# Expert phase of a two-layer attention and mixture-of-experts kernel: a new expert table read with one load, and gate/up and down further behind their tile's transposes

**Profiler page.** The page is one execution under the profiler, slowest core; times in us unless marked ns, Lnnn a source line. Parts: engine busy times, 40 slices in busy tenths (PEclk is TensorE's granted clock), DMA queues, the critical chain, the costliest instruction groups (busy, mean ns, idle before and its releaser), DMA issues.

```text
span 3384.7 us, 53365 instructions
## 1 busy us (share of the span) xinstructions
PE 2691.7 (80%) x15200; PEld 2037.1 (60%) x15201; DVE 1776.4 (52%) x5704; ACT 1492.8 (44%) x3972; POOL 1015.5 (30%) x1126
## 2 busy tenths in 40 slices
PE   7999999999994777777768999999999994777500
PEld 5666666666673666666655666666666763666400
DVE  4666667667664333333335666666666663333333
ACT  4655556555552222222225566566565561222100
POOL 2343343333333300000004434434434334000276
PEclk9999999999997998999989999999999997999755
DMA  4111111111113333333334222222222134333355
GB/s 158 54 56 48 57 54 48 59 49 51 56 51 71 127 115 102 111 110 107 114 99 143 70 68 74 69 66 76 68 63 79 63 64 94 107 116 105 115 178 172
DMA packets 202629, 294.70 MB, mean 87 GB/s; under 512 B 29910, under 2 KB 151002, under 8 KB 202076
## 3 DMA queue, kind: packets, MB, share of 16 engines
q1 hardware_dynamic: 159756, 185.09, 17.0%
q0 software_dynamic: 38224, 104.91, 10.2%
q10 hardware_dynamic: 4608, 4.20, 0.8%
HBM read 157.75 MB, written 136.34 MB: 87 GB/s over the span
## 4 chain that ended last, share of the span: by engine, by line
PE 49%; DVE 16%; issue 14%; ACT 11%; POOL 6%; DMA 3%; SPq 0%; DVEq 0%; POOLq 0%; ACTq 0%
PE ps L1309 12%; ACT W L649 9%; PE ps L1317 6%; PE ps L1143 6%; PE ps L1160 5%; PE ps L1301 4%; DVE mx L811 3%; POOL xsort L486 3%; PE ps L1185 3%; PE ps L1124 2%; PE ps L1174 2%; POOL ygath L519 2%; PE ps L1242 2%; PE ps L1322 1%; PE ps L1128 1%
## 5 line engine op out<-in xcount | busy, mean ns | idle before, releaser
L649 ACT ACTIVATE W<-ps,nmx 128x120 f32<-128x120 f32 x2048 | 539.4, 402 | 200.8 <-DVE nmx L814 200.6
L1160 PE MATMUL ps<-KB,Q 128*128 128x480 f32 x1024 | 456.9, 579 | 52.7 <-ACT W L649 48.4
L1309 PE MATMUL ps<-wgu,ygath 128*128 x1664 | 475.8, 412 | 4.5 <-issue 4.5
L1052 DVE TENSOR_TENSOR ygath<-ygath,ps 128x128 f32<-128x128 f32 x416 | 119.5, 287 | 684.2 <-ACT ygath L712 684.2
L486 POOL DMA_INDIRECT xsort<-xn,xidx x384 | 375.3, 977 | 243.8 <-DVE xidx L1002 133.5
L519 POOL DMA_INDIRECT ygath<-ysort,yidx x400 | 388.7, 972 | 154.8 <-issue 94.0
L1301 PE MATMUL ps<-cst,ygath 128*128 128x128 f32 x832 | 178.0, 298 | 276.3 <-issue 214.1
L707 ACT ACTIVATE ygath<-ps 128x256 f32<-128x256 f32 x416 | 159.4, 383 | 539.2 <-PE ps L1301 539.0
L811 DVE TENSOR_REDUCE mx<-ps 128x8 f32<-128x960 f32 x256 | 295.6, 1155 | 177.2 <-PE ps L1160 176.3
L528 POOL TENSOR_TENSOR rstd<-ve,cst 128x2 f32<-128x2 f32 x128 | 91.0, 711 | 911.4 <-DVE ve L769 909.2
L1160 PEld LDWEIGHTS ps<-KB,Q 128*128 128x128 f32 x1024 | 181.6, 189 | 261.0 <-issue 129.2
(11 more groups left out here) (153 smaller groups left out, 4211.3 us busy)
## 6 DMA issues: line engine op xcount, KB each, us to landing
ygath<-xsort SPq DMA_DIRECT2D x416, 128.0 KB, 2.0
ysort<-ygath SPq DMA_DIRECT2D x208, 256.0 KB, 2.3
based<-XO SPq DMA_DIRECT2D x64, 256.0 KB, 2.0
XL<-in_x SPq DMA_DIRECT2D x32, 256.0 KB
wgu<-in_wgu SPq DMA_DIRECT2D x2, 4096.0 KB, 14.4
XL<-based SPq DMA_DIRECT2D x32, 256.0 KB
X<-based SPq DMA_DIRECT2D x32, 256.0 KB
out_x<-X SPq DMA_DIRECT2D x32, 256.0 KB, 2.3
```

What stands on the lines that cost most here:

```text
L649: ins = e.activation(prob[s][i][:, t, j, :], ps[:, sbank(s, i) + t, j * LK:(j + 1) * LK], ACT.Exp, bias=nmx[s][:, i, t, j:j + 1], scale=SCALE)
L1160: mm = e.matmul(ps[:, sbank(s, i) + t, 0:G * LK], Q[s][:, i, t * P:(t + 1) * P], KB[s][:, i, :, :].rearrange("p j k -> p (j k)"), start=Tr ...
L1309: mm = e.matmul(ps[:, 2 + h, 0:2 * F], xtT[h][:, c, :], wgu[:, bass.ds(x * (DC * 2 * F) + c * 2 * F, 2 * F)], start=(c == 0), stop=(c == D ...
```

**Starting point.**

- median of 3 runs: 3399.73 us
- lowest and highest of them: 3392.16 and 3405.9 us
- the profiled execution, first to last instruction: 3384.7 us
- PE busy: 2691.7 us, 80% of it
- DVE, ACT, POOL busy: 52%, 44%, 30%
- mean granted clock of TensorE: 0.929

**Reference program.**

```python
x = x + L0_xattn(layernorm(x), ctx)          # 16 heads
x = x + L0_ffn(layernorm(x))                 # 16 experts, 4 for each token
x = x + L1_xattn(layernorm(x), ctx, mask)
x = x + L1_ffn(layernorm(x))                 # 16 experts, 2 for each token

def ffn(x):                                  # x: 8192 tokens of 256
    cw = weights of the chosen experts, by a router
    routed = sum over e of (silu(x @ Wg[e]) * (x @ Wu[e])) @ Wd[e] * cw[:, e]
    return routed + (silu(x @ Sg) * (x @ Su)) @ Sd
```

**Change tried.** The table is split. `row_tab` holds the starting rows as before. `exp_tab` holds for each four of tiles eight words in a row: the experts of the four tiles that GU works on in this four (two behind), and of those that D works on (four behind). PE reads the eight with one load. In PE's step GU now belongs to tile n - 2, D to n - 4, T to n, HT to n - 3, in that order, so GU and D come ahead of T. ACT and DVE follow: Silu of n - 2 ahead of the x copy of n; product of n - 2, y copy of n - 4, hT copy of n - 3. The tail has four steps instead of three. SP fills the tables with four DMAs instead of two.

```diff
-        tab = sb("tab", [1, 2, NTMAX + 3], I32)
+        row_tab = sb("row_tab", [1, NTMAX + 4], I32)
+        exp_tab = sb("exp_tab", [1, (NTMAX // 4 + 1) * 8], I32)
...
-            four(t0 + last, False, 3)
+            four(t0 + last, False, 4)
...
-                for k in range(2):
-                    e.dma_start(tab[:, k, 3 * k:3 * k + NTMAX], tabd[L][k:k + 1, :]).then_inc(tb_ld, 16)
-                e.wait_ge(tb_ld, 32 * (L + 1))
+                fours = exp_tab[:].rearrange("o (w c) -> o w c", c=8)
+                n = NT[L]
+                e.dma_start(row_tab[:, 0:NTMAX], tabd[L][0:1, :]).then_inc(tb_ld, 16)
+                for c, ago in ((0, 2), (4, 4)):
+                    e.dma_start(fours[:, 1:n // 4 + 1, c:c + 4],
+                                tabd[L][1:2, 4 - ago:4 - ago + n].rearrange("o (w r) -> o w r", r=4)
+                                ).then_inc(tb_ld, 16)
+                e.dma_start(fours[:, 0, 2:4], tabd[L][1:2, 0:2]).then_inc(tb_ld, 16)
+                e.wait_ge(tb_ld, 64 * (L + 1))
...
-                    e.load(row_regs, tab[0:1, 0, bass.ds(n, 4)])
+                    e.load(row_regs, row_tab[0:1, bass.ds(n, 4)])
@@ ACT, expert_phase, step @@
+                    if not (edge and (n < 2 or n > NT[L] + 1)):
+                        _, h, c = tile(2, r, w, c2)
+                        e.wait_ge(eGU[h], c)
+                        e.activation(hg[h], ps[:, 2 + h, 0:F], ACT.Silu).then_inc(eG[h], 1)
                     if not (edge and n >= NT[L]):
...
-                    if not (edge and (n < 1 or n > NT[L])):
-                        _, h, c = tile(1, r, w, c2)
-                        e.wait_ge(eGU[h], c)
-                        e.activation(hg[h], ps[:, 2 + h, 0:F], ACT.Silu).then_inc(eG[h], 1)
...
-            e.memset(tab[:], 0)
+            e.memset(exp_tab[:], 0)
@@ DVE, expert_phase, step: product, y copy, hT copy @@
-                        _, h, c = tile(1, r, w, c2)
+                        _, h, c = tile(2, r, w, c2)
...
-                        q, h, c = tile(3, r, w, c2)
+                        q, h, c = tile(4, r, w, c2)
...
-                        if q % 2 == 0 and not (edge and n < 7 and L == 0):
-                            e.wait_ge(yst[q // 2], (w if r == 3 else w - 1) * 16)
+                        if q % 2 == 0 and not (edge and n < 8 and L == 0):
+                            e.wait_ge(yst[q // 2], (w - 1) * 16)
...
-                        _, h, c = tile(2, r, w, c2)
+                        _, h, c = tile(3, r, w, c2)
@@ PE, expert_phase @@
-                def experts(n, regs):
-                    e.load(regs, tab[0:1, 1, bass.ds(n, 4)])
-                    return [e.snap(x, min_val=0, max_val=E - 1) for x in regs]
                 def tile_experts_of(n, k):
-                    return experts(n + 2, expert_regs[k][0]), experts(n, expert_regs[k][1])
+                    e.load(expert_regs[k], exp_tab[0:1, bass.ds(n * 2, 8)])
+                    x = [e.snap(x, min_val=0, max_val=E - 1) for x in expert_regs[k]]
+                    return x[0:4], x[4:8]
...
-                    if not (edge and n >= NT[L]):
-                        e.wait_ge(xl[r], 16 * w + 16)
...
-                    if not (edge and (n < 1 or n > NT[L])):
-                        _, h, k = tile(1, r, w, c2)
+                    if not (edge and (n < 2 or n > NT[L] + 1)):
+                        _, h, k = tile(2, r, w, c2)
...
-                    if not (edge and n < 3):
-                        _, h, k = tile(3, r, w, c2)
+                    if not (edge and n < 4):
+                        _, h, k = tile(4, r, w, c2)
...
-                    if not (edge and (n < 2 or n > NT[L] + 1)):
-                        _, h, k = tile(2, r, w, c2)
+                    if not (edge and n >= NT[L]):
+                        e.wait_ge(xl[r], 16 * w + 16)
...
+                    if not (edge and (n < 3 or n > NT[L] + 2)):
+                        _, h, k = tile(3, r, w, c2)
...
```

More of the change, by code:

```diff
@@ L1095, in _ @@
         def _(e):
-            expert_regs = [[[e.alloc_register(f"expert{k}{x}{r}") for r in range(4)] for x in range(2)]
-                           for k in range(2)]
+            expert_regs = [[e.alloc_register(f"expert{k}{r}") for r in range(8)] for k in range(2)]
             def attention_phase(L):
@@ L1318, in step @@
                                  start=True, stop=True).then_inc(eD[h], 1)
-                    if not (edge and (n < 2 or n > NT[L] + 1)):
-                        _, h, k = tile(2, r, w, c2)
+                    if not (edge and n >= NT[L]):
+                        e.wait_ge(xl[r], 16 * w + 16)
+                        for c in range(DC):
+                            mm = e.transpose(ps[:, r % 2, c * P:(c + 1) * P],
+                                             xt[r][:, c * P:(c + 1) * P], ident)
+                        mm.then_inc(eT_ps[r % 2], 1)
+                    if not (edge and (n < 3 or n > NT[L] + 2)):
+                        _, h, k = tile(3, r, w, c2)
                         e.wait_ge(eH[h], k)
```

**Effect.** Faster: a run takes 7.7% less time than it did.

The changed kernel takes 3137.86 us (median of 4 runs, 3132.83 to 3140.24) against 3399.44 of the kernel before (4 runs): a ratio of 0.9234, 95% interval 0.921 to 0.9257.

A forecast was written before the change was run, and what follows sets the result against it. PE's own register loads were taken to stall the expert loops and lower the clock; 50 passes from 19.2 to 14.2 us save 250, phase ends 1, so span 3384.7 becomes 3134, plus 15.0 is 3149, said as 3150 us; range 3115 to 3235.

The forecast's parts named there:

- The low clock is left with 1.7 us a pass: Expert loops: of a 19.2 us pass, 13.0 is work, 4.5 stalls, and the rest is PE at low clock.
- two idle stretches (4.5 us): PE's stalls at a pass's head and before its third step, about 2.26 us each.
- f + 2a = 0.54: Estimated us for the new eight-word load: fixed f = 0.07 plus a = 0.23 for each of two aligned groups.
- one load for two: At each of 100 loop stalls, one load with its arithmetic and spacing goes, saving 1.25 us.
- priced by the word: Rival: eight words cost 2.0 us, so each stall gains only about 0.2 us; 3378 us, chance 0.08.
- In an undisturbed step nothing is gained: The new order saves nothing in a PE step without a stall, already PE's own 1.62 us.
- -0.22 + 0.25 at a stall: New order: T as cover during the load saves 0.22 us; register operations and copies ahead of GU give back 0.25.
- About 0.85 at the head and 0.3 in the middle, 1.1: Predicted us left of a pass's two PE stalls after the change, down from 4.5.
- The sum of -1.7 a stall: Predicted us change of each PE loop stall: -1.25 - 0.46 - 0.22 + 0.25.
- I expect its 1.7 us to go as well: Expert loops: with shorter stalls the low clock's 1.7 us a pass was to vanish.
- 3197 us is in the same band as 3210 to 3235: Rivals sharing chance 0.12: one load still priced 1.01 us (3197), or low clock stays after the head's stall (3210 to 3235).
- 15.0 above that span: Gap between the run median 3399.7 and the profiled span 3384.7, added to the 3134 us span forecast to give 3149.

The follow-up runs named there:

- order-only kernel: The changed kernel's new order, but with the old table and its two unaligned loads of four words: 3320.96 us, ratio 0.977 to the kernel before.
- both later versions (3084 and 3087 us): Two one-edit variants of the changed kernel: D following T by five tiles, 3084.15 us; both loads of a pass moved ahead of D's wait, 3087.5 us.

**Why the prediction was right, point by point.**

**The bound.** Right: PE's own stream and not another engine set the expert loops' pace. Only the split of the pass was off. "The low clock is left with 1.7 us a pass" was a remainder, and it was 1.15. The stalls took the difference: I counted two idle stretches (4.5 us) and left out what follows each of them, T at 0.43 instead of 0.22. Row 0.56 of the earlier trace rows showed that, and I read it as low clock alone. That the clock is low in the loops shows in the earlier trace rows and not in the earlier trace rows: 33 of the 40 digits there are nines, most of the loops' among them.

**The load.** "f + 2a = 0.54" measured 0.592, and the f and a that the new rows give (0.07 and 0.26 for a group) are near the guess's own 0.07 and 0.23. What the sum booked to "one load for two", 1.25 of its 1.7 us a stall, is not what one load fewer gives by itself: 33 or 36 us over 100 stalls, 0.3 to 0.4 each. The place of the words gives the rest. The sum of both holds all the same, as the forecast had both. The rule of the Trainium skill (Runtime: NRT & Kernel Launch, section Instruction fetch mechanics), some 200 ns a register even for bulk, does not agree with this trace for aligned words loaded from SBUF, 0.592 / 8 = 0.074 us; the loads that begin out of place come near it, 1.93 / 8 = 0.24. The rival "priced by the word" was real, then: it is what the same kernel does with its table one word off, 3285 us. Its 3378 was too high by 93, as it left the clock as it was and took the two old loads for 2.0 us a stall; they are 2.31 in the mean, and of the 2.26 us that a pass gains with the table one word off 1.03 is clock.

**The order.** "In an undisturbed step nothing is gained" and -0.22 + 0.25 at a stall: this was wrong in size. With the cheap load it gains 0.2 us a pass (14.27 to 14.07), by the chains all of it at the head: there the 0.25 that I gave back was too much. With the dear loads it gains 1.53 us a pass, a case the forecast never asked about; 0.88 of that is clock and some 0.5 the shorter loads.

**Each stall.** "About 0.85 at the head and 0.3 in the middle, 1.1": it is 0.72 and 0.36, 1.08. The sum of -1.7 a stall was -3.95 / 2 = -1.98, from a start that was 0.5 a pass larger than I had it. The short term is the load's. It went by the median of 1.01, but two of a pass's four loads take 1.3: 4.62 us a pass before and 1.18 after are 1.72 a stall, not 1.01 + 0.46.

**The clock.** "I expect its 1.7 us to go as well": it went, all of it. The argument, that a wait of 1.34 us in the attention phase leaves the clock at 1.00, held. (The aside that 3197 us is in the same band as 3210 to 3235 is a slip; nothing hangs on it.) The runs show longer stalls. With the table one word off, 1.81 us of issue at the head and 1.45 in the middle leave the first loop's clock at 1.00; in the second loop the head's stall is 1.91, and 4 of its 16 passes hold a low stretch, a clock of 0.98. In the order-only kernel, with 2.06 to 2.32 at the head, 18 of 48 passes hold one. In the kernel before, with 2.32 to 2.69 at the head and up to 2.09 in the middle, 43 do: in 32 it lies behind the head's stall, in 11 behind the middle one. Stalls of one length are found with and without it, so the length alone doesn't settle it:

```profile
1133.30:1670.60 537.30, 432.76 (x2306) 359.06 (x2305) 211.01 (x768) 169.40 (x512) 1.62 (x2) 1.00 0.40 125
2822.50:3079.70 257.20, 207.88 (x1082) 172.12 (x1081) 99.39 (x360) 79.41 (x240) 0.00 (x0) 0.98 0.39 122
```

**The other queues and D.** Right: in the loops PE waits for nothing but its own stream. D's two waits, 1.4 us, lie outside the loops and are about the 1.5 of before, so the 0.3 us of slack held with GU alone between HT and D.

**From span to median.** The span forecast, 3134, is the one measured, 3133.9, and that close it is by luck. The passes gave 255 us and not 250, and the phases' ends some 4 and not 1 (what is left of the span's 250.8). Against that the second layer's attention phase, which no edit touches, took 1059.0 us from its first matmul to its last, 8.4 more than the 1050.6 of the profiled execution before; in the other runs here it takes 1054 to 1067. The step that missed by 12 us is "15.0 above that span". The profiled execution of the changed kernel took 3135.79 us for a span of 3133.9, so 1.9 lie around a span. Later runs of the kernel before have as much, 3398.66 us for a span of 3396.8. So the profiled execution shown there ended some 13 us below the median of the runs, the short attention phase being perhaps part of it, and I carried that over as if it were overhead. With 1.9 the forecast would have been 3136.

**What to carry to other kernels.**

Lay tables that an engine loads into registers so that each load begins at a multiple of four words: here eight words cost 0.59 us in place and 1.93 out of it. Then ask where the stream stands before the load: a load ahead of a wait that is late anyway is free up to that wait's length, one behind it is covered only by what was issued between, and both later versions (3084 and 3087 us) came of nothing else than moving the wait or the load. And price a stall with what follows it: the slow first step and, here with PE idle for 1.9 to 2.7 us, in some passes or most, the lower clock. Gains of that kind don't add.

**What was not expected of the hardware.**

After a stall the next step runs slower at full clock: GU 1.12 for 0.86, T 0.43 for 0.22. And loads that go word by word don't have one duration. In the kernel before two of a pass's four loads take 1.0 us and two 1.30 and 1.33 in the mean; in the order-only kernel nearly all take 1.0; eight words took 1.94 at one place of the stream and 2.29 at another, from the same addresses. Aligned ones stayed at 0.59 in both places. What makes them longer was not tried and stays open. So does what else decides on the low clock: the middle stall of 2.06 us brings it in 33 passes of 48 with three useless matmuls at the head, and in one with eight.
